# Attention columns reordered, one block transpose for the fifth block, and the output projection in three pieces of pixels

## The chip, the cores and the metric

The kernel runs on one core of a Trainium2 chip. The metric is the device time of one execution in microseconds, from the first to the last instruction and what little lies around it; lower is better. Engines are named as in the profile: PE is TensorE (PEld its weight loads), DVE VectorE, ACT ScalarE, POOL GpSimd, SP SyncE.

## The reference

A block of a segmentation network on x of shape 8 x 256 x 160 x 160, float32:

```python
q = prelu(bn(conv1x1(feature, q_w)), q_alpha)            # 256 -> 32 channels; k and val likewise
qr = q.transpose(0, 3, 2, 1).reshape(B * W, H, IC)
kr = k.transpose(0, 3, 1, 2).reshape(B * W, IC, H)
att = softmax(matmul(qr, kr), axis=-1)                    # one 160 x 160 matrix per image column
for w, d in ((d1_w, 1), (d2_w, 3), (d3_w, 5)):
    t = relu(bn(dconv(val, w, d)))                        # dilated 3x3, 32 -> 32 channels
    branches.append(matmul(att, t.transpose(0, 3, 1, 2).reshape(B * W, H, IC)))
res = concatenate(branches, axis=0).reshape(B, W, H, 3 * IC).transpose(0, 3, 2, 1)
out = prelu(bn(conv1x1(res, o_w)) + feature, o_alpha)     # 96 -> 256 channels
```

The branches are concatenated along the batch, and the reshape then mixes images: one image of `res` holds attended columns of several images. This is why the output work of an image can start only after three images have been attended.

## The kernel before, in words

Each of the 8 images goes through a **rows stage** and a **columns stage**. In the rows stage 16 chunks of x come in, `qkv` projects them to q, k and v (48 matmuls a chunk), ScalarE computes the leaking part (`leak`), VectorE adds and takes the maximum into `q_img`, `k_img` and `v_img` (`keep_qkv`, counted by `kept`), and twelve `conv` calls of the dilated convolutions follow; the first three are put among the chunks by the table `EARLY`. Their results go to `t_main` and, for the last 32 rows, to `t_rest`.

The **columns stage** has 40 steps; a step `u` treats four columns of the image, one in each quarter of the partitions. TensorE makes the scores of step u+1 into PSUM (`scores`, weights from `qdiag`, which GpSimd stages), VectorE takes row maxima (`row_max`), ScalarE the exponentials (`exponentials`, into `prob`). A column has 160 rows, that is 128 and a rest of 32: `turn_prob` turns the first 128 columns of the probabilities on TensorE (five pieces; ScalarE copies four, VectorE the last), and the rest of 32 is turned by VectorE into `pdiag`, whose off-diagonal blocks are zero, so that a matmul with all 128 partitions of `t_rest` picks one quarter. `attend` multiplies (20 matmuls with `pdiag`, 20 with `probT`), `normalise` divides and the result is stored to DRAM in three DMAs from ScalarE's queue (`store_attended`).

From image 3 on, each step also finishes 640 output pixels of an earlier image: SP loads attended values and x, `turn_z` turns, ScalarE copies (`keep_zc`), `project` multiplies with `wout`, VectorE adds x (`residual`), ScalarE computes `rbuf`, the relu of the negated sum (`negative_part`), VectorE finishes (`prelu_out`), and ScalarE's queue stores (`store_out`). The last three images' output work is a tail of its own.

Every engine's program is written out in order by hand; semaphores tie them, and the order of calls inside `columns` on each engine is the order of its queue. Nothing is scheduled by a tool. Most buffers of a step are double (`m = u % 2`); the PSUM banks are shared by hand:

```python
s_ps = [lo[:, 0], lo[:, 1]]
pt_ps = [lo[:, 2], lo[:, 3]]
pv_ps = hi[:, 0]
pr_ps = [hi[:, 1], hi[:, 2], hi[:, 3]]
turn_ps = [pr_ps[0], pr_ps[1]]
```

Of the kernel before, what the change touches and what calls it, by code (L numbers as in the profile page):

```python
# [13 lines left out]
IC = 32  # L14
# [27 lines left out]
EARLY = {10: 0, 11: 1, 12: 2}  # L42
# [49 lines left out]
def build(nc, x, wq, wk, wv, wd1, wd2, wd3, wo, bn_row, bn_col, alpha, out):  # L92
# [8 lines left out]
    with ExitStack() as ctx:  # L101
# [13 lines left out]
        ident = sb("ident", [128, 128])  # L115
        signed_quarter = sb("signed_quarter", [128, G])
# [26 lines left out]
        with ExitStack() as columns_stage:  # L143
# [3 lines left out]
            pdiag = sb("pdiag", [128, 2, NQ, 128], columns_stage)  # L147
# [7 lines left out]
        def carve(img, parts, at, count, n):  # L155
# [23 lines left out]
        PR_AT = ((1, 2), (0, 2))  # L179
        pr_pairs = [hi[:, 2:4, 0:2 * W], hi[:, 1:4:2, 0:2 * W]]  # L180
# [26 lines left out]
        pdiag_clear = sem("pdiag_clear")  # L207
        pdiag_done = sem("pdiag_done")
# [28 lines left out]
        CONSTS = 3 + G  # L237
# [4 lines left out]
                  s_done: 4, exp_done: NQ, pa_kept: 1, pt_kept: 1, pdiag_done: 1, pv_done: 2, o_kept: 1,  # L242
                  z_added: 4, z_done: 1, pr_done: 1, zt_turned: 2, zc_kept: 2,
# [6 lines left out]
        def _(sp):  # L250
# [46 lines left out]
            def load_for_proj(k, v, m):  # L297
# [8 lines left out]
                sp.wait_ge(z_added, (k * NCH + v) * 2 + 2)  # L306
# [59 lines left out]
        def _(pool):  # L366
# [10 lines left out]
            for t in (ident[:, :], signed_quarter[:, :]):  # L377
                const(pool.memset(t, 0.0))
            const(pool.affine_select(out=ident[:, :], in_=ident[:, :], compare_op=ALU.not_equal, fill=1.0,
                                     base=0, pattern=[[-1, 128]], channel_multiplier=1))  # L380
            for g in range(G):
                const(pool.memset(signed_quarter[IC * g:IC * g + IC, g:g + 1], 1.0))
            assert done[0] == CONSTS

            def stage_q(b, u, m):
# [6 lines left out]
                    ALU.mult).then_inc(q_staged, 1)  # L392

            def columns(b, k=None):
# [11 lines left out]
                pool.sem_inc(waited, 1)  # L406
# [13 lines left out]
        def _(pe):  # L420
# [56 lines left out]
            def rows_to_qkvt(b, k=None):  # L477
# [5 lines left out]
                if k is not None:  # L483
                    pe.wait_ge(z_added, k * (2 * NCH) + 4)
                    pe.wait_ge(zc_kept, k * (2 * NCH) + 2)
# [29 lines left out]
            def attend(b, u, m):  # L515
                U = b * NCH + u
                pe.wait_ge(pdiag_done, U + 2)
# [14 lines left out]
            def turn_z(V, k, i, m):  # L532
                pe.wait_ge(zt_in[m], (k * NH + i + 1) * 16)

                pe.wait_ge(z_added, V * 2 + 4)
# [454 lines left out]
```

## Time and profile before

| what | us |
|---|---|
| median of 3 timed runs (4403.34 to 4428.14) | 4419.69 |
| the profiled execution | 4387.16 |
| its span, first to last instruction | 4385.4 |
| PE busy in the span | 3744.4 (85%) |
| PEld busy | 2713.1 (62%) |
| DVE busy | 2624.3 (60%) |
| ACT busy | 1716.0 (39%) |
| POOL busy | 602.0 (14%) |

Busy is the time in which an engine had an instruction running. A share of the whole span is a mean over stages that have different limits, so it does not say which engine sets a stage's time; that is read in the rows of single steps.

### The profile page before, as it was taken

To read this page: it belongs to the slowest core of one execution; us is meant where nothing else is said; L and a number is where in the kernel's file an instruction comes from. 1 tells how busy PE (TensorE), PEld (TensorE's weight loads), DVE (VectorE), ACT (ScalarE), POOL (GpSimd) and SP (SyncE) were. 2 spreads that over 40 slices of the span, in tenths; PEclk is the share of its full clock that TensorE was granted. 3 is DMA by queue.
4 is the path that set the end of the run, shared out by engine and by line. 5 is a ranking of instruction groups with operands and counts; after the bars stand their busy time and mean duration, and the time that the engine had idled before them with its cause. 6 is when DMAs were issued, how large, how long until landed. Compare 5 with 4: busy or idle time off the path is not lost.

```text
span 4385.4 us, 167218 instructions
## 1 busy us (share of the span) xinstructions
PE 3744.4 (85%) x69312; PEld 2713.1 (62%) x69312; DVE 2624.3 (60%) x4844; ACT 1716.0 (39%) x3365; POOL 602.0 (14%) x352
## 2 busy tenths in 40 slices
PE   7997899889888888888888888888888988877877
PEld 3686478468646665466655666556664666655555
DVE  4285347428534886248852588526875268867877
ACT  3253234324323453234432344324443244534444
POOL 0041023004101220012200222002220022200000
PEclk9999999899999999999999999999999999988988
DMA  7114323421434777347773477725776157789999
GB/s 240 51 56 145 122 57 122 162 51 55 146 122 130 229 228 241 108 141 231 227 252 93 144 232 242 252 68 159 230 255 218 51 183 231 230 301 351 374 352 346
DMA packets 571356, 814.38 MB, mean 186 GB/s; under 512 B 67872, under 2 KB 406784, under 8 KB 570624
## 3 DMA queue, kind: packets, MB, share of 16 engines
q1 hardware_dynamic: 356864, 515.44, 37.3%
q10 hardware_dynamic: 213760, 288.39, 18.7%
q8 instruction: 555, 9.09, 0.9%
q14 instruction: 177, 1.45, 0.1%
HBM read 499.65 MB, written 288.36 MB: 180 GB/s over the span
## 4 chain that ended last, share of the span: by engine, by line
PE 45%; DVE 21%; issue 14%; DMA 8%; ACT 7%; ACTq 2%; DVEq 1%; POOL 0%; SPq 0%; POOLq 0%
PE lo L470 11%; PE hi L470 8%; PE hi L437 7%; DVE zbuf L742 6%; ACT rbuf L890 6%; DVE pdiag L718 5%; PE lo L500 5%; PE hi L441 4%; DMA out<-t_main 3%; PE hi L606 3%; PE hi L524 3%; DVE nmax L708 2%; DMA attended<-obuf 2%; PE hi L528 2%; DVE t_main L789 2%
## 5 line engine op out<-in xcount | busy, mean ns | idle before, releaser
L875 ACT ACTIVATE prob<-lo,nmax 128x160 f32<-128x160 f32 x1600 | 531.5, 402 | 769.3 <-DVE nmax L708 751.5
L388 POOL TENSOR_TENSOR qdiag<-q_img,signed_quarter 128x640 f32<-128x640 f32 x320 | 583.6, 1825 | 1338.4 <-PE lo L500 1338.3
L551 PE MATMUL hi<-zc,wout 97*128 97x320 f32 x1600 | 558.6, 453 | 218.7 <-DVE zbuf L742 202.7
L470 PE MATMUL lo<-v_img,wconv 32*32 32x320 f32 (+6 forms) x16128 | 493.1, 511 | 110.8 <-issue 60.2
L500 PE MATMUL lo<-k_img,qdiag 128*128 128x160 f32 x3200 | 528.2, 314 | 38.0 <-POOL qdiag L388 34.2
L500 PEld LDWEIGHTS lo<-k_img,qdiag 128*128 128x128 f32 x3200 | 461.9, 196 | 63.3 <-issue 41.6
L470 PEld LDWEIGHTS lo<-v_img,wconv 32*32 32x32 f32 x16128 | 334.1, 105 | 264.6 <-issue 203.7
L748 DVE SCALAR_TENSOR_TENSOR zbuf<-rbuf,unleak,zbuf 128x1280 f32<-128x1280 f32 x200 | 310.2, 1551 | 289.2 <-ACT rbuf L890 289.2
L551 PEld LDWEIGHTS hi<-zc,wout 97*128 97x128 f32 x1600 | 262.6, 192 | 353.8 <-DVE zbuf L742 301.6
L718 DVE STREAM_TRANSPOSE pdiag<-prob 32x160 f32<-32x160 f32 x1280 | 426.6, 333 | 13.3
L606 PE MATMUL hi<-k_img,wout 96*128 96x320 f32 x960 | 336.9, 501 | 102.4 <-ACT k_img L923 94.6
L821 ACT ACTIVATE leak<-hi,leakbias,alphas 128x400 f32<-128x400 f32 (+1 forms) x384 | 272.2, 712 | 360.3 <-DVE k_img L664 129.4
L524 PE MATMUL hi<-t_rest,pdiag 128*32 128x97 f32 x12800 | 347.4, 256 | 66.2 <-DVE obuf L730 66.2
L890 ACT ACTIVATE rbuf<-zbuf 128x1280 f32<-128x1280 f32 x200 | 254.4, 1272 | 340.3 <-DVE zbuf L742 317.0
L524 PEld LDWEIGHTS hi<-t_rest,pdiag 128*32 128x32 f32 x12800 | 276.0, 113 | 175.8 <-issue 172.4
L470 PE MATMUL hi<-v_img,wconv 32*32 32x480 f32 (+8 forms) x11520 | 353.9, 516 | 25.9 <-DVE v_img L670 14.6
L708 DVE TENSOR_REDUCE nmax<-lo 128x3 f32<-128x480 f32 (+1 forms) x640 | 337.0, 567 | 56.6 <-PE lo L500 51.8
L437 PE MATMUL hi<-xa,wqkv 128*32 128x400 f32 x3072 | 314.1, 527 | 44.8 <-DVE t_rest L653 21.0
L681 DVE TENSOR_SCALAR t_main<-lo,colbias 128x640 f32<-128x640 f32 (+1 forms) x48 | 82.8, 1725 | 445.3 <-PE lo L470 445.3
L528 PE MATMUL hi<-t_main,probT 128*32 128x97 f32 x12800 | 342.8, 254 | 2.9 <-issue 2.9
L742 DVE TENSOR_TENSOR zbuf<-hi,xbuf 128x640 f32<-128x640 f32 x400 | 328.3, 821 | 23.2 <-PE hi L551 8.8
L470 PEld LDWEIGHTS hi<-v_img,wconv 32*32 32x32 f32 x11520 | 246.6, 103 | 123.9 <-issue 77.7
(73 smaller groups left out, 4110.9 us busy)
## 6 DMA issues: line engine op xcount, KB each, us to landing
xa<-x SPq DMA_DIRECT2D x192, 800.0 KB, 7.1
xbuf<-x SPq DMA_DIRECT2D x200, 640.0 KB, 5.3
out<-zbuf ACTq DMA_DIRECT2D x200, 640.0 KB, 4.7
attended<-obuf ACTq DMA_DIRECT2D x960, 80.0 KB
t_main<-x SPq DMA_DIRECT2D x120, 640.0 KB, 9.5
out<-t_main ACTq DMA_DIRECT2D x120, 640.0 KB, 7.7
t_main<-x SPq DMA_DIRECT2D x64, 800.0 KB, 10.9
zt<-attended SPq DMA_DIRECT2D x200, 240.0 KB, 4.9
```

What stands on the lines that cost most here:

```text
L388: pool.tensor_tensor(qdiag[:, m].rearrange("c q (g p) -> c q g p", g=G), q_img[:, u, :].rearrange("c (p q) -> c q p", q=NQ).unsqueeze(2).t ...
L437: mm = pe.matmul(bank[IC * g:IC * g + IC, 0:PXQ], wqkv[:, t, n, :], rows[:, :, :, WG * g:WG * g + WG].rearrange("p n r w -> p r n w"), sta ...
L470: mm = pe.matmul(banks[IC * o:IC * o + IC, g, 0:rows * cols].rearrange("p (r w) -> p r w", r=rows)[:, r0:r1, c0:c1], wconv[IC * g:IC * g + ...
L500: mm = pe.matmul(s_ps[n][:, H * a:H * a + H], qdiag[:, m, q, :], k_img[:, u, :], start=True, stop=True)
L524: pe.matmul(pv_ps[IC * g:IC * g + IC, NV * q:NV * q + NV], pdiag[:, m, q, IC * g:IC * g + IC], t_rest[:, u, :], start=(q == 0), stop=False)
L528: mm = pe.matmul(pv_ps[IC * g:IC * g + IC, NV * q:NV * q + NV], probT[:, m, q, IC * g:IC * g + IC], t_main[:, WG * g + u, :], start=False, ...
L551: pe.matmul(pr_ps[PR_AT[n][f]][:, 0:2 * W], wout[:, 128 * f:128 * f + 128], zc[:, m, 2 * W * n:2 * W * n + 2 * W], start=True, stop=True). ...
L606: pe.matmul(tail_pr[2 * n + f][:, 0:2 * W], wout[0:NB, 128 * f:128 * f + 128], ring_zc[:, m % 2, 2 * W * n:2 * W * n + 2 * W], start=True, ...
L718: turned = dve.transpose(pdiag[part, m, :, part], prob[part, m, :, 128:H])
L742: dve.tensor_tensor(zbuf[:, m, :, rows], pr_pairs[n], xbuf[:, m, :, rows], ALU.add).then_inc(z_added, 1)
L875: act.activation(prob[:, m, q].rearrange("p (n c) -> p n c", n=NQ), s_ps[n][:, H * a:H * a + H].rearrange("p (c n) -> p n c", n=NQ), ACT.E ...
L890: act.activation(rbuf[:, :], zbuf[:, m].rearrange("p t n -> p (t n)"), ACT.Relu, scale=-1.0).then_inc(r_ready, 1)
```

## The change

On each engine the order of the calls in `columns` changes. TensorE does all of the projection, then `attend` of the step before, and turns the probabilities last, where it did the turning between the two halves of the projection. VectorE's last-tile copy and ScalarE's copy of the first tiles move to the start of the next step. The rest of 32 columns is turned by one VectorE transpose into `pcol` (128 partitions at once, 32 columns for each row set); in place of zeros in the weights, `t_rest` is now spread by GpSimd into `t_apart`, four copies, each masked to one quarter (`part_rest`, a new instruction in each of the 320 steps). The memset of `pdiag` goes. The projection's 640 pixels are done as 256 + 256 + 128, each piece of both channel halves in one PSUM bank, so that there are three residual additions of 512, 512 and 256 elements. The table `EARLY` puts each early convolution one chunk later.

```diff
-EARLY = {10: 0, 11: 1, 12: 2}
+EARLY = {11: 0, 12: 1, 13: 2}
...
+        PR_PARTS = ((0, 256), (256, 512), (512, R * W))
+        PR_AT = (2, 0, 1)
+        pr_parts = [pr_ps[a][:, 0:KT * (z - y)].rearrange("p (t n) -> p t n", t=KT) for a, (y, z) in zip(PR_AT, PR_PARTS)]
...
+            def part_rest(b, u, m):
+                U = b * NCH + u
+
+                pool.wait_ge(pv_done, U + 1)
+                pool.tensor_tensor(
+                    t_apart[:, m],
+                    t_rest[:, u, :].unsqueeze(1).to_broadcast([128, G, NV]),
+                    quarter[:, :].unsqueeze(2).to_broadcast([128, G, NV]),
+                    ALU.mult).then_inc(t_parted, 1)
...
-                pool.memset(pdiag[:, :, :, :], 0.0).then_inc(pdiag_clear, 1)
                 stage_q(b, 0, 0)
+                pool.wait_ge(rest_in, (b + 1) * (16 * G * G) + 16)
                 for u in range(WG):
                     if u + 1 < WG:
                         stage_q(b, u + 1, (u + 1) % 2)
+                    part_rest(b, u, u % 2)
...
-                        pe.matmul(pv_ps[IC * g:IC * g + IC, NV * q:NV * q + NV], pdiag[:, m, q, IC * g:IC * g + IC],
-                                  t_rest[:, u, :], start=(q == 0), stop=False)
+                        pe.matmul(pv_ps[IC * g:IC * g + IC, NV * q:NV * q + NV], pcol[:, m, q, :],
+                                  t_apart[:, m, g, :], start=(q == 0), stop=False)
...
+                y, z = PR_PARTS[n]
                 for f in range(KT):
-                    if n == 1 and f == 1:
-
-                        pe.wait_ge(z_added, V * 2 + 5)
-                    pe.matmul(pr_ps[PR_AT[n][f]][:, 0:2 * W], wout[:, 128 * f:128 * f + 128],
-                              zc[:, m, 2 * W * n:2 * W * n + 2 * W], start=True, stop=True).then_inc(pr_done, 1)
+                    mm = pe.matmul(pr_parts[n][:, f, :], wout[:, 128 * f:128 * f + 128], zc[:, m, y:z], start=True, stop=True)
+                mm.then_inc(pr_done, 1)
...
-                        project(k * NCH + u, 0, m)
-                    turn_prob(b * NCH + u, m)
-                    if k is not None:
-                        project(k * NCH + u, 1, m)
+                        for n in range(len(PR_PARTS)):
+                            project(k * NCH + u, n, m)
...
                     if u > 0:
                         attend(b, u - 1, 1 - m)
+                    turn_prob(b * NCH + u, m)
                 attend(b, WG - 1, 1)
...
-                for g in range(G):
-                    part = slice(IC * g, IC * g + IC)
-                    turned = dve.transpose(pdiag[part, m, :, part], prob[part, m, :, 128:H])
-                turned.then_inc(pdiag_done, 1)
+                dve.transpose(pcol[:, m], prob[:, m, :, 128:H]).then_inc(pcol_done, 1)
...
+                    if u > 0:
+                        keep_last_tile(U - 1, 1 - m)
                     if u + 1 < WG:
                         row_max(U + 1, 1 - m)
                     if k is not None:
-                        residual(k * NCH + u, k, u // 2, 0, m)
-                    keep_probT(U, m)
+                        for n in range(len(PR_PARTS)):
+                            residual(k * NCH + u, k, u // 2, n, m)
+                    turn_rest(U, m)
                     if k is not None:
-                        residual(k * NCH + u, k, u // 2, 1, m)
                         prelu_out(k * NCH + u, m)
...
+                    if u > 0:
+                        keep_first_tiles(U - 1, 1 - m)
                     if k is not None:
                         keep_zc(k * NCH + u, m)
...
-                    if u + 1 == WG:
-                        keep_first_tiles(U, m)
-                    else:
-                        exponentials(U + 1, 1 - m, lambda: keep_first_tiles(U, m))
+                    if u + 1 < WG:
+                        exponentials(U + 1, 1 - m)
```

How the queues stand before and after, first VectorE, one step of the columns stage in an image with output work. `nmax` are the row maxima, `zbuf<-hi,xbuf` the residual, `zbuf<-rbuf,unleak,zbuf` the prelu. Before:

```order
L708 TENSOR_REDUCE nmax<-lo 128x3 [waits s_done]
L707 REGISTER_ALU
L708 TENSOR_REDUCE nmax<-lo 128x2 [waits s_done]
L741 ISA [waits z_out1,xb_in1]
L742 TENSOR_TENSOR zbuf<-hi,xbuf 128x2x320 [waits pr_done]
L713 ISA
L718 STREAM_TRANSPOSE pdiag<-prob 32x5x32 [waits pv_done,exp_done]
L718 STREAM_TRANSPOSE pdiag<-prob 32x5x32 x3
L720 REGISTER_ALU
L721 COPY probT<-lo 128x128 [waits pt_done]
L741 REGISTER_ALU
L742 TENSOR_TENSOR zbuf<-hi,xbuf 128x2x320 [waits pr_done]
```

After, the same place, from the last-tile copy of the step before to the prelu:

```order
L732 COPY probT<-lo 128x128 [waits pt_done]
L719 ISA
L720 TENSOR_REDUCE nmax<-lo 128x3 [waits s_done]
L719 REGISTER_ALU
L720 TENSOR_REDUCE nmax<-lo 128x2 [waits s_done]
L748 ISA
...
L753 TENSOR_TENSOR zbuf<-hi,xbuf 128x2x256 [waits pr_done]
...
L753 TENSOR_TENSOR zbuf<-hi,xbuf 128x2x128 [waits pr_done]
L725 ISA
L728 STREAM_TRANSPOSE pcol<-prob 128x160 [waits pv_done,exp_done]
L757 REGISTER_ALU
L759 SCALAR_TENSOR_TENSOR zbuf<-rbuf,unleak,zbuf 128x1280 [waits r_ready]
```

The residuals now stand together, and the turning stands behind the last of them, directly ahead of the prelu.

ScalarE in the same steps, from the second part of the exponentials on. Before:

```order
L855 ACTIVATE probT<-lo 128x512 [waits pt_done]
L873 REGISTER_ALU
L875 ACTIVATE prob<-lo,nmax 128x160 [waits max_done]
L875 ACTIVATE prob<-lo,nmax 128x160
L864 ISA [waits o_kept]
L864 DMA attended<-obuf 4x32x160
...
L887 ISA
L890 ACTIVATE rbuf<-zbuf 128x1280 [waits z_done,z_added]
L884 ACTIVATE zc<-hi 96x320 [waits z_turned]
```

After:

```order
L888 ACTIVATE prob<-lo,nmax 128x160 [waits max_done]
L888 ACTIVATE prob<-lo,nmax 128x160
L877 ISA [waits o_kept]
L877 DMA attended<-obuf 4x32x160
...
L898 ISA
L901 ACTIVATE rbuf<-zbuf 128x1280 [waits z_done,z_added]
L868 ACTIVATE probT<-lo 128x512 [waits pt_done]
L895 ACTIVATE zc<-hi 96x320 [waits z_turned]
```

The copy of probT moved from among the exponentials to behind `rbuf`; the three stores of `attended` still stand between exponentials and `rbuf`.

GpSimd, after the change; before, the `qdiag` row alone repeats:

```order
L421 ISA
L391 ISA [waits rest_in]
L392 TENSOR_TENSOR qdiag<-q_img,signed_quarter 128x640 [waits s_done]
L402 TENSOR_TENSOR t_apart<-t_rest,quarter 128x388 [waits pv_done]
L391 ISA
L392 TENSOR_TENSOR qdiag<-q_img,signed_quarter 128x640 [waits s_done]
```

Between two stagings of q there is now one `t_apart`, which waits for an attention that has ended (`pv_done`).

## Rows read from the trace of the kernel before

**Rows 1.** The page's first line.
```profile
span 4385.4 us, 167218 instructions
```

**Rows 2.** One image's columns stage with output work: window, busy us, clock, DMA.
```profile
1375.00:1711.00 336.00, 282.55 (x4388) 222.58 (x4392) 255.09 (x479) 158.16 (x361) 78.44 (x41) 0.97 0.72 233
```

**Rows 3.** Timeline of one step of image 3: start, us, engine, instruction.
```profile
1502.51 1.05 DVE L708 TENSOR_REDUCE nmax<-lo 128x3 f32<-128x480 f32 x2
...
1503.47 0.82 DVE L742 TENSOR_TENSOR zbuf<-hi,xbuf 128x640 f32<-128x640 f32 x1
1503.73 0.56 ACTq L864 DMA_DIRECT2D attended<-obuf  x1
...
1504.04 0.61 ACT L855 ACTIVATE probT<-lo 128x512 f32<-128x512 f32 x1
1504.20 1.38 DVE L718 STREAM_TRANSPOSE pdiag<-prob 32x160 f32<-32x160 f32 x4
...
1505.08 1.04 PE L524 MATMUL hi<-t_rest,pdiag 128*32 128x97 f32 x40
1505.17 0.56 ACTq L864 DMA_DIRECT2D attended<-obuf  x1
1505.61 0.29 DVE L721 COPY probT<-lo 128x128 f32<-128x128 f32 x1
...
1505.93 0.82 DVE L742 TENSOR_TENSOR zbuf<-hi,xbuf 128x640 f32<-128x640 f32 x1
...
1506.79 1.27 ACT L890 ACTIVATE rbuf<-zbuf 128x1280 f32<-128x1280 f32 x1 [1.58 <-DVE zbuf L742]
...
1506.88 0.76 PE L540 MATMUL hi<-ident,zt 80*96 80x80 f32 x8
...
1507.48 1.56 PE L500 MATMUL lo<-k_img,qdiag 128*128 128x160 f32 x10
...
1507.97 0.74 ACT L884 ACTIVATE zc<-hi 96x320 f32<-96x320 f32 x2
1508.10 1.55 DVE L748 SCALAR_TENSOR_TENSOR zbuf<-rbuf,unleak,zbuf 128x1280 f32<-128x1280 f32 x1 [1.34 <-ACT rbuf L890]
...
1508.88 1.24 PE L551 MATMUL hi<-zc,wout 97*128 97x320 f32 x4
1509.12 1.98 POOL L388 TENSOR_TENSOR qdiag<-q_img,signed_quarter 128x640 f32<-128x640 f32 x1 [5.87 <-PE lo L500]
...
1509.96 0.60 PE L508 MATMUL lo<-ident,prob 128*128 128x128 f32 x4
...
1510.48 1.05 DVE L708 TENSOR_REDUCE nmax<-lo 128x3 f32<-128x480 f32 x2
```

**Rows 4.** Timeline of one step of image 0, TensorE's rows.
```profile
281.52 1.63 PE L500 MATMUL lo<-k_img,qdiag 128*128 128x160 f32 x10
...
283.62 1.04 PE L524 MATMUL hi<-t_rest,pdiag 128*32 128x97 f32 x40
...
285.43 1.62 PE L500 MATMUL lo<-k_img,qdiag 128*128 128x160 f32 x10
```

**Rows 5.** Waits (us in total, times, longest), and one chunk's projections in the timeline.
```profile
PE lo L470 <- DVE v_img L670: 50.1, 24, 2.2
...
1763.01 2.89 PE L437 MATMUL hi<-xa,wqkv 128*32 128x400 f32 x32
...
1765.71 1.96 PE L441 MATMUL hi<-xa,wqkv 128*32 128x500 f32 x16
```

**Rows 6.** GpSimd's memset: ns min/median/max, first and last start.
```profile
L407 POOL MEMSET pdiag<- x8: 1215/1219/1233, 220.3 to 3523.7; 128x1280 f32 x8
```

**Rows 7.** Timeline near the end of image 3's columns stage, ScalarE.
```profile
1676.11 3.95 ACTq L864 DMA_DIRECT2D attended<-obuf  x1
1680.23 1.27 ACT L890 ACTIVATE rbuf<-zbuf 128x1280 f32<-128x1280 f32 x1 [6.11 <-issue]
```

**Rows 8.** GpSimd's qdiag: ns min/median/max, first and last start.
```profile
L388 POOL TENSOR_TENSOR qdiag<-q_img,signed_quarter x320: 1580/1979/2120, 221.6 to 3817.0; 128x640 f32<-128x640 f32 x160
```

More of the change, by code:

```diff
@@ L115, in build @@
         ident = sb("ident", [128, 128])
+        quarter = sb("quarter", [128, G])
         signed_quarter = sb("signed_quarter", [128, G])
@@ L146, in build @@
             probT = sb("probT", [128, 2, FIRST + 1, 128], columns_stage)
-            pdiag = sb("pdiag", [128, 2, NQ, 128], columns_stage)
+            pcol = sb("pcol", [128, 2, NQ, IC], columns_stage)
+            t_apart = sb("t_apart", [128, 2, G, NV], columns_stage)
             obuf = sb("obuf", [128, 2, ND, NQ * IC], columns_stage)
@@ L375, in const @@
                 pool.wait_ge(consts, done[0])
-            for t in (ident[:, :], signed_quarter[:, :]):
+            for t in (ident[:, :], quarter[:, :], signed_quarter[:, :]):
                 const(pool.memset(t, 0.0))
@@ L380, in _ @@
                                      base=0, pattern=[[-1, 128]], channel_multiplier=1))
-            for g in range(G):
-                const(pool.memset(signed_quarter[IC * g:IC * g + IC, g:g + 1], 1.0))
+            for t in (quarter, signed_quarter):
+                for g in range(G):
+                    const(pool.memset(t[IC * g:IC * g + IC, g:g + 1], 1.0))
             assert done[0] == CONSTS
@@ L709, in row_max, with turn_rest, keep_last_tile @@
                                       AX_X, ALU.max, negate=True).then_inc(max_done, 1)
-            def keep_probT(U, m):
+            def turn_rest(U, m):
                 dve.wait_ge(exp_done, U * NQ + 2 * NQ)
                 dve.wait_ge(pv_done, U + 1)
-                for g in range(G):
-                    part = slice(IC * g, IC * g + IC)
-                    turned = dve.transpose(pdiag[part, m, :, part], prob[part, m, :, 128:H])
-                turned.then_inc(pdiag_done, 1)
+                dve.transpose(pcol[:, m], prob[:, m, :, 128:H]).then_inc(pcol_done, 1)
+            def keep_last_tile(U, m):
                 dve.wait_ge(pt_done, U * 2 + 2)
@@ L739, in residual @@
                     dve.wait_ge(z_out[m], (k * NH + i) * 16 + 16)
-                rows = slice(2 * W * n, 2 * W * n + 2 * W)
-                dve.wait_ge(pr_done, V * 4 + (2 * n + 3))
-                dve.tensor_tensor(zbuf[:, m, :, rows], pr_pairs[n], xbuf[:, m, :, rows],
+                part = slice(*PR_PARTS[n])
+                dve.wait_ge(pr_done, V * 3 + (n + 2))
+                dve.tensor_tensor(zbuf[:, m, :, part], pr_parts[n], xbuf[:, m, :, part],
                                   ALU.add).then_inc(z_added, 1)
@@ L868, in store_out, with exponentials @@
                 act.dma_start(out_rows[(3 * k) % B, :, :, v * (R * W):(v + 1) * (R * W)], zbuf[:, m]).then_inc(z_out[m], 16)
-            def exponentials(U, m, between=None):
+            def exponentials(U, m):
                 for q in range(NQ):
@@ L877, in exponentials @@
                                    bias=nmax[:, m, q:q + 1]).then_inc(exp_done, 1)
-                    if q == SQ - 1 and between is not None:
-                        between()
             def keep_zc(V, m):
```

33 lines of the change are left out of this document (16 added, 17 removed).

## The prediction, made before the change was timed

> **What bounds the kernel now.** The page gives a span of 4385.4 us [rows 1]. A mean over stages with different limits says little, so I read a table by stage next and then the timeline of single steps, in which one sees what each engine's next start waits for. The program has three kinds of stretch: per image a rows stage (projections and convolutions), per image a columns stage of 40 steps, and the tail of three images. The tail is not touched. In the columns stage of images 0 to 2 there is no output work; a step lasts 285.43 - 281.52 = 3.91 us and TensorE goes from scores to turning to attention and back to scores without a hole [rows 4]. TensorE sets that stage. In images 3 to 7 each step also finishes 640 output pixels, and one image takes about 336 us [rows 2].
>
> There a step lasts 1510.48 - 1502.51 = 7.97 us [rows 3], and VectorE's starts close it without a hole but one. With R = 1502.51, the start of the row maxima: first residual R+0.96, four turnings +1.69, last-tile copy +3.10, second residual +3.42, then a wait until ScalarE has written rbuf (start +4.28), prelu +5.59, normalising, next maxima +7.97. So VectorE and ScalarE's rbuf, one after the other, are the loop. TensorE's own work in a step is 0.60 + 1.40 (turn z, scores, by their starts), 2.13 for the projection, 0.55 for five turnings, 1.80 and a 0.15 change of tile for the attention: 6.63 us.
>
> The profiled execution took 4387.2 us; the median of the timed runs is 4419.7, 32.5 higher. I make the sum against 4387.2 and carry the difference over.
>
> **The early convolutions.** Each early convolution now stands one chunk of rows later, and still needs only the chunk it needed. Before, TensorE came to it while VectorE was still keeping that very chunk: 24 waits (three per image), 50.1 us [rows 5]. After, a chunk of projections lies between, 2.70 + 1.96 = 4.66 us of TensorE work by the rows of one chunk, against a longest wait of 2.2: the wait is covered. ScalarE and VectorE finish the extra chunk under the convolution. Chunk 11 of x must come sooner, straight after chunks 9 and 10, as chunk 10 had to before: I allow 3 us. Gain 47 us; bounds 30 and 50.
>
> **The memset.** It stood on GpSimd ahead of the first qdiag, without which TensorE can't begin the stage; 8 times 1.22 us [rows 6]: gain 10. At the end of each image the last attention no longer has another attention between it and the last turning, and the last-tile copy (0.29) stands ahead of it: loss 3.
>
> **The step of images 3 to 7.**
> - One 128x160 turning replaces four of 32x160 at 0.35 from start to start. No row has 128 partitions; it lies between 0.33 (same 160 elements in each partition) and 1.38 (all four). It now stands behind the last residual, where VectorE waits for rbuf at least 1.3 us, so either costs nothing. Without that cover it would cost 0.33.
> - Three residuals (512, 512, 256 elements) replace two of 640 at 0.82. By their starts 640 elements take 0.73; scaled with the elements (my estimate, with a small fixed part) 0.60 and 0.60, and 0.42 for the last with its end; at most 0.73, 0.73 and 0.82. They end at R+2.58 (at most R+3.24).
> - What is late next is ScalarE. Its queue holds the three stores of attended between the exponentials and rbuf. The first store begins at R+1.22, just after the second maximum, the third at R+2.66 and ends at R+3.22 [rows 3]. At the end of an image a store of 3.95 us ended at 1680.06 and rbuf started at 1680.23 [rows 7]: the instruction behind a store waits for it. Before, this was over 1 us before the residuals' end and cost nothing. Now rbuf starts at R+3.39, not R+2.61. So the split of the residuals is hidden too.
> - From there as before: prelu 1.31 after rbuf's start, 2.38 from there to the instruction behind the normalising, and the last-tile copy 0.32: a loop of 3.39 + 1.31 + 2.38 + 0.32 = 7.40 us.
> - GpSimd gets a second instruction per step, t_apart, 388 elements, right behind it the next qdiag (640). qdiag takes 1.58 at least, and 1.98 in these steps [rows 3, 8]. t_apart: 0.96 by elements, at most 1.58; I take 1.0. It is released by the attention's end, not by the scores as qdiag was.
> - The row of 1.98 shows that GpSimd and VectorE hinder each other: it starts 1.02 into prelu, and is 0.40 longer than at its shortest, of 0.53 for which they overlap. Prelu is VectorE's only frequent instruction with both inputs in SBUF. No row has the opposite order, prelu arriving while GpSimd runs. The bounds are no delay and prelu waiting for the qdiag to end. In the new step it arrives so: at period 7.40 attention ends at R+2.8, t_apart runs to 3.9, qdiag to 5.5, and prelu is due at 4.70. I take the full wait, since the same pair in the other order was nearly fully held. By the Trainium skill, "SBUF — State Buffer", section "Who interferes with whom", the one that starts first holds the shared port for the whole instruction and the other blocks; by it the sum would be this one too, without it the first rival.
> - The wait then feeds back: a later prelu delays R, thus attention is earlier against R. The loop is closed over two steps: prelu to next maxima 2.70; maxima to rbuf 3.39; rbuf to the copies of probT and zc and the projection 1.17 + 0.48 + 0.74 + 0.17 = 2.56; projection and attention 2.13 + 0.15 + 1.88 = 4.16; GpSimd 0.08 + 1.0 + 1.59 + 0.03 = 2.70. That is 15.51 for two steps, 7.75 each. TensorE's 6.63 fits.
> - Projection: columns stay 1280 x 2 passes; x4 of 320 columns take 1.08 from start to start, so 2.16 before. Turnings of 128 columns go at 0.11, so 128-column pieces are no dearer per column. Cost nothing; an attention row of 97x32 keeps its shape.
>
> Gain 7.97 - 7.75 = 0.22 per step. The first and last steps of an image have other limits (stores that queue); I count 180 of 200: 40 us.
>
> **The step of images 0 to 2.** Same instructions on TensorE: 3.91 stays. GpSimd needs 2.6 of 3.91. The closest cover is the probT copy, now first in ScalarE's step behind the three stores. With S the start of scores, the first six of ten score matmuls are done, and the maxima start, near S+1.1 (an estimate from 1.56 for all ten); the stores are through 3.39 later, the copy ends another 0.61 later, at S+5.1; attention wants it at S + 3.91 + 1.46 = S+5.37. Slack 0.25; cost nothing, and this cover is thin.
>
> **Sum:** 47 + 10 - 3 + 40 = 94. 4387.2 - 94 = 4293; against the median 4419.7 - 94 = 4326.
>
> **The rivals.**
> - *Prelu is not held* (VectorE reads on while GpSimd runs). Then 7.40 holds: 0.57 x 180 = 103, with 54 from elsewhere 157: 4263. For it: prelu is 1.55 with GpSimd's qdiag starting inside it; against: it never met this order.
> - *The stores don't hold rbuf*, or are issued sooner. Then rbuf is at R+2.61, the VectorE loop is 6.62 and TensorE's 6.63 becomes the bound: 1.3 x 180 = 234, in all 288: 4132; if prelu is held as well, (15.51 - 0.78) / 2 = 7.37, in all 162: 4258. Rows 7 speak against it.
> - *t_apart costs as much as qdiag.* 16.1 / 2 = 8.05, 0.08 worse than now: -14 + 54 = 40 gained: 4380.
> - *Slower: the stores' issue gets longer*, because loads and stores come denser. At 0.72 each now. With d each the step is 7.40 + 3(d - 0.72) or 7.75 + 1.5(d - 0.72), and in images 0 to 2 some 105 steps wait 3(d - 0.72) - 0.25. At d = 1.0: 8.24, +0.27 x 180 = 49, and 0.59 x 105 = 62, less 54: 57 slower, 4477. It decides from d = 0.93 up. For it: stores of 3.95 where prefetches crowd [rows 7]; against: 0.56 in all rows of the plain steps, at 0.72 DMA share [rows 2].
>
> **How the numbers follow.** Forecast 0.45; prelu not held 0.22; stores don't hold rbuf 0.08 (half at 4132); dear t_apart 0.13; slower 0.08; early convolutions gain nothing (4373) 0.04. The time is 4326. The range 4245 to 4390 leaves out the deep half case, the slower one and edges of the others. Change by 0.5% (22 us) is about what a measurement of this kernel tells from none. Faster 0.83, within 0.07, slower 0.10: the cases at 4380 and 4373 are still faster by more, but near the edge.
>
> **What would show it.** The wait of early convolutions for v_img gone from TensorE's waits; rbuf starting 0.17 behind the third store and no longer named by the residual; prelu starting as a qdiag ends, later than 1.31 behind rbuf's start; a period of 7.75 in images 3 to 7 and 3.91 in images 0 to 2; t_apart near 1.0. The forecast is wrong if prelu starts 1.31 behind rbuf in all steps, if rbuf overtakes the stores, or if the short steps rise above 3.91.

## The result and the profile after

| | before | after |
|---|---|---|
| median of the timed runs, us | 4420.19 (4403.34 to 4428.14, 4 runs) | 4236.36 (4223.69 to 4251.02, 4 runs) |
| the profiled execution, us | 4387.16 | 4244.04 |

The ratio is 0.959, with a 95% interval of 0.9545 to 0.9635: 4.1% faster, 181 us of 4420, give or take 20. Forecast were 4326 us, a gain of 94, and a range from 4245. The direction was right; the size was off by half, and the time lies 9 us below the range. The interval of the gain reaches from 161 to 201 us: its lower end would lie inside the range (a gain of 175 at 4245), the forecast's 94 is far outside.

The page after, its first line, to be read with [rows 1]:

```profile
span 4242.1 us, 168578 instructions
```

A step of image 3 after the change, from the timeline (start, us, engine, instruction), as [rows 3] were before. It begins 0.2 us ahead of the row maxima at R = 1504.40:

```profile
1504.20 0.28 DVE L732 COPY probT<-lo 128x128 f32<-128x128 f32 x1
1504.40 1.05 DVE L720 TENSOR_REDUCE nmax<-lo 128x3 f32<-128x480 f32 x2
...
1505.37 1.61 DVE L753 TENSOR_TENSOR zbuf<-hi,xbuf 128x512 f32<-128x512 f32 x3
1505.46 1.04 PE L539 MATMUL hi<-t_apart,pcol 128*32 128x97 f32 x40
1505.62 0.56 ACTq L877 DMA_DIRECT2D attended<-obuf  x1
...
1506.35 1.26 ACTq L877 DMA_DIRECT2D attended<-obuf  x2
1506.89 0.33 DVE L728 STREAM_TRANSPOSE pcol<-prob 128x160 f32<-128x160 f32 x1
...
1507.44 0.83 POOL L402 TENSOR_TENSOR t_apart<-t_rest,quarter 128x388 f32<-128x388 f32 x1 [5.41 <-PE hi L543]
...
1507.78 1.27 ACT L901 ACTIVATE rbuf<-zbuf 128x1280 f32<-128x1280 f32 x1 [1.16 <-DVE zbuf L753]
...
1508.23 1.60 POOL L392 TENSOR_TENSOR qdiag<-q_img,signed_quarter 128x640 f32<-128x640 f32 x1
...
1509.09 2.10 DVE L759 SCALAR_TENSOR_TENSOR zbuf<-rbuf,unleak,zbuf 128x1280 f32<-128x1280 f32 x1 [1.86 <-ACT rbuf L901]
...
1510.23 2.44 PE L564 MATMUL hi<-zc,wout 97*128 97x256 f32 x12 [0.25 <-ACT zc L895]
...
1512.21 1.04 DVE L720 TENSOR_REDUCE nmax<-lo 128x3 f32<-128x480 f32 x2
```

The residuals end at R+2.58, the last store's issue at R+3.21, and rbuf starts at R+3.38. The profile names the residual as rbuf's releaser (1.16), but that had been done for 0.8 us; it was the store ahead in ScalarE's own queue. Prelu starts 1.31 behind rbuf and lasts 2.10, where before the change it lasted 1.55 in all 200 cases: it arrived while GpSimd's qdiag was running. The wait lies inside prelu's record; its start stays 1.30 to 1.33 behind rbuf's in all 200 steps. This step takes 7.81 us. The next rows are a step of 7.18, whose prelu begins 0.07 ahead of the end of qdiag and is not held, and behind it the beginning of the next held one:

```profile
1515.38 1.62 POOL L392 TENSOR_TENSOR qdiag<-q_img,signed_quarter 128x640 f32<-128x640 f32 x1
...
1515.63 1.27 ACT L901 ACTIVATE rbuf<-zbuf 128x1280 f32<-128x1280 f32 x1 [1.21 <-DVE zbuf L753]
...
1516.93 1.55 DVE L759 SCALAR_TENSOR_TENSOR zbuf<-rbuf,unleak,zbuf 128x1280 f32<-128x1280 f32 x1 [1.90 <-ACT rbuf L901]
...
1518.08 2.44 PE L564 MATMUL hi<-zc,wout 97*128 97x256 f32 x12 [0.95 <-ACT zc L895]
...
1519.39 1.05 DVE L720 TENSOR_REDUCE nmax<-lo 128x3 f32<-128x480 f32 x2
...
1522.43 0.83 POOL L402 TENSOR_TENSOR t_apart<-t_rest,quarter 128x388 f32<-128x388 f32 x1 [5.43 <-PE hi L543]
...
1524.07 2.10 DVE L759 SCALAR_TENSOR_TENSOR zbuf<-rbuf,unleak,zbuf 128x1280 f32<-128x1280 f32 x1 [1.86 <-ACT rbuf L901]
```

So the steps alternate here: one held, one not. Twenty-eight steps of image 3, from the first of these two starts to the second, average 7.49 us:

```profile
1377.42 1.05 DVE L720 TENSOR_REDUCE nmax<-lo 128x3 f32<-128x480 f32 x2
1587.04 1.04 DVE L720 TENSOR_REDUCE nmax<-lo 128x3 f32<-128x480 f32 x2
```

Before, the same 28 steps (1415.58 to 1637.36) averaged 7.92. The forecast had 7.75 and 7.97. Over 28 such steps in each of images 3 to 7, 140 in all, prelu is longer than 1.6 us in 91 and lasts 1.82 on average: 0.27 above its own 1.55.

The two instructions of GpSimd over the whole execution (ns min/median/max), to be read with [rows 8]; the new one is cheaper than the 1.0 us taken for it:

```profile
L392 POOL TENSOR_TENSOR qdiag<-q_img,signed_quarter x320: 1578/1604/2851, 214.6 to 3670.5; 128x640 f32<-128x640 f32 x160
```
```profile
L402 POOL TENSOR_TENSOR t_apart<-t_rest,quarter x320: 827/834/1975, 217.7 to 3684.7; 128x388 f32<-128x388 f32 x160
```

Images 0 to 2, TensorE's rows of one step, against [rows 4]: the step is 286.00 - 282.14 = 3.86 us, 0.05 less than before, and attention still follows without a hole. The thin cover of the probT copy held: in the next step the copy ends at 287.32, and attention starts at 287.52, a slack of 0.20 where the forecast had 0.25.

```profile
282.14 1.52 PE L514 MATMUL lo<-k_img,qdiag 128*128 128x160 f32 x10
...
283.59 1.04 PE L539 MATMUL hi<-t_apart,pcol 128*32 128x97 f32 x40
...
285.40 0.66 PE L522 MATMUL lo<-ident,prob 128*128 128x128 f32 x4
...
286.00 1.52 PE L514 MATMUL lo<-k_img,qdiag 128*128 128x160 f32 x10
```

Here is where the 143 us between the two profiled executions lie, by the starts of the row maxima: from the first to the last maxima of an image, the five images with output work take 1555.2 us before and 1465.3 after (-90), the other three 496.7 and 492.3 (-4); between images, and ahead of the first, 1782.2 and 1724.2 (-58); behind the last maxima, mostly the tail that the change doesn't touch, 551.2 and 560.3 (+9).

### The profile page after: what moved, and what is told of

The parts are those of the page before. It is cut to its first block, busy times and chain, and to the rows that moved or that the text cites. A ratio compares the mean times of both kernels' runs of the same rounds, so it can differ in the third digit from the quotient of the medians.

```text
span 4242.1 us, 168578 instructions
## 1 busy us (share of the span) xinstructions
PE 3736.8 (88%) x70112; PEld 2831.7 (67%) x70112; DVE 2317.2 (55%) x4084; ACT 1726.9 (41%) x3365; POOL 785.1 (19%) x669
## 4 chain that ended last, share of the span: by engine, by line
PE 45%; issue 16%; ACTq 10%; ACT 9%; DVE 9%; DMA 8%; DVEq 1%; POOL 0%; SPq 0%; POOLq 0%
PE lo L484 11%; ACTq L877 8%; PE hi L484 8%; PE hi L451 7%; ACT rbuf L901 6%; PE hi L455 5%; PE lo L514 4%; PE hi L618 3%; DVE nmax L720 3%; DMA attended<-obuf 3%; DMA out<-t_main 3%; PE hi L539 2%; ACT prob L888 2%; PE hi L543 2%; DVE t_main L802 2%
## 5 line engine op out<-in xcount | busy, mean ns | idle before, releaser
L564 PE MATMUL hi<-zc,wout 97*128 97x256 f32 (+1 forms) x2400 | 502.1, 360 | 143.8 <-ACT zc L895 143.8
L564 PEld LDWEIGHTS hi<-zc,wout 97*128 97x128 f32 x2400 | 420.0, 195 | 233.5 <-ACT zc L895 188.4
L759 DVE SCALAR_TENSOR_TENSOR zbuf<-rbuf,unleak,zbuf 128x1280 f32<-128x1280 f32 x200 | 356.5, 1783 | 399.6 <-ACT rbuf L901 399.6
L484 PE MATMUL lo<-v_img,wconv 32*32 32x320 f32 (+8 forms) x16128 | 482.9, 500 | 63.7 <-issue 63.7
L392 POOL TENSOR_TENSOR qdiag<-q_img,signed_quarter 128x640 f32<-128x640 f32 x320 | 519.0, 1623 | 8.5 <-PE lo L514 8.3
L402 POOL TENSOR_TENSOR t_apart<-t_rest,quarter 128x388 f32<-128x388 f32 x320 | 269.0, 841 | 1234.0 <-PE hi L543 1234.0
L539 PE MATMUL hi<-t_apart,pcol 128*32 128x97 f32 x12800 | 342.5, 254 | 58.7 <-DVE probT L732 43.1
L539 PEld LDWEIGHTS hi<-t_apart,pcol 128*32 128x32 f32 x12800 | 272.6, 112 | 105.9 <-issue 83.2
L753 DVE TENSOR_TENSOR zbuf<-hi,xbuf 128x512 f32<-128x512 f32 (+1 forms) x600 | 323.6, 591 | 18.7 <-PE hi L564 12.7
L618 PEld LDWEIGHTS hi<-k_img,wout 96*128 96x128 f32 x960 | 198.2, 217 | 187.3 <-DVE t_main L796 88.1
```

Source lines behind the costliest of these rows:

```text
L392: pool.tensor_tensor(qdiag[:, m].rearrange("c q (g p) -> c q g p", g=G), q_img[:, u, :].rearrange("c (p q) -> c q p", q=NQ).unsqueeze(2).t ...
L484: mm = pe.matmul(banks[IC * o:IC * o + IC, g, 0:rows * cols].rearrange("p (r w) -> p r w", r=rows)[:, r0:r1, c0:c1], wconv[IC * g:IC * g + ...
L539: pe.matmul(pv_ps[IC * g:IC * g + IC, NV * q:NV * q + NV], pcol[:, m, q, :], t_apart[:, m, g, :], start=(q == 0), stop=False)
L564: mm = pe.matmul(pr_parts[n][:, f, :], wout[:, 128 * f:128 * f + 128], zc[:, m, y:z], start=True, stop=True)
L618: pe.matmul(tail_pr[2 * n + f][:, 0:2 * W], wout[0:NB, 128 * f:128 * f + 128], ring_zc[:, m % 2, 2 * W * n:2 * W * n + 2 * W], start=True, ...
L759: dve.scalar_tensor_tensor(out=z, in0=rbuf[:, :], scalar=unleak[:, 3:4], in1=z, op0=ALU.mult, op1=ALU.add).then_inc(z_done, 1)
```

## The experiments

Means of a step are over the same 28 steps in each of images 3 to 7 (140 steps), unless a row is shown. Theory 1 is the forecast's mechanism: ScalarE's stores hold rbuf, and GpSimd holds prelu where it comes first. "Ratio" is to the kernel before on the same chip, with its 95% interval; such an interval is 17 to 31 us wide, and a difference between two medians is no surer than that.

**The changed kernel again**, unaltered, beside the kernel before.

> The changed kernel itself, unaltered, beside the kernel before on one chip. It fixes the yardstick for the next three. Both theories: ratio 0.959 again (0.954 to 0.964); in images 3 to 7 the step alternates between 7.14 and 7.81 us, mean 7.48.

Measured: 4232.07 us, ratio 0.9617 (0.9587 to 0.9646), mean step 7.49. It is the yardstick for the next three, which ran beside it.

**GpSimd's qdiag first.**

```diff
                 stage_q(b, 0, 0)
+                stage_q(b, 1, 1)
                 pool.wait_ge(rest_in, (b + 1) * (16 * G * G) + 16)
                 for u in range(WG):
-                    if u + 1 < WG:
-                        stage_q(b, u + 1, (u + 1) % 2)
+                    if u + 2 < WG:
+                        stage_q(b, u + 2, u % 2)
                     part_rest(b, u, u % 2)
```

> Only the order on GpSimd is altered: the qdiag of step u+2, which needs only scores, goes ahead of t_apart, which needs an attention that ends later. So only t_apart (0.83 us) lies between the attention's end and the prelu. Theory 1 (prelu is held by a GpSimd instruction that was there first, qdiag of 1.61 us, in every other step): t_apart ends near R+3.6, prelu is due at R+4.69, so prelu is 1.55 us everywhere, the step is 7.14 in all steps of images 3 to 7, and the time is 45 to 65 us (1.1 to 1.5%) below the changed kernel's. Theory 2 (the alternation and the long prelus come from elsewhere, such as DMA writes or an accounting of the profile): steps stay 7.14 and 7.81, no change.

Measured: 4203.00 us, ratio 0.9538 (0.9509 to 0.9566), 29 us below the yardstick. One and a half steps of its timeline:

```profile
1500.11 1.55 DVE L760 SCALAR_TENSOR_TENSOR zbuf<-rbuf,unleak,zbuf 128x1280 f32<-128x1280 f32 x1 [1.86 <-ACT rbuf L902]
...
1501.09 2.03 POOL L392 TENSOR_TENSOR qdiag<-q_img,signed_quarter 128x640 f32<-128x640 f32 x1 [1.79 <-PE lo L515]
...
1505.61 0.84 POOL L402 TENSOR_TENSOR t_apart<-t_rest,quarter 128x388 f32<-128x388 f32 x1 [2.50 <-PE hi L544]
...
1507.40 1.55 DVE L760 SCALAR_TENSOR_TENSOR zbuf<-rbuf,unleak,zbuf 128x1280 f32<-128x1280 f32 x1 [1.89 <-ACT rbuf L902]
```

Prelu is 1.55 again and it is qdiag that waits (2.03), as before the change. The alternation of 7.14 and 7.81 is gone: steps are 7.15 and 7.26, mean 7.22. The five columns stages are 43 us shorter than after the change, of which the medians show 29, for parts that the edit doesn't touch differ between executions (the last section). Theory 1 holds in its mechanism: prelu lasts 1.55 in all 140 steps. Theory 2 falls. The size missed: 45 to 65 were expected, and 29 measured.

**ScalarE's rbuf first.**

```diff
-                    if u > 1:
-                        store_attended(b, u - 2, m)
                     if k is not None:
                         negative_part(k * NCH + u, m)
+                    if u > 1:
+                        store_attended(b, u - 2, m)
```

> Only ScalarE's order is altered: rbuf goes ahead of the three stores of attended. Theory 1 (the stores' issue holds rbuf, which starts at R+3.38 where the last residual ends at R+2.6): rbuf starts near R+2.63, and since the hold of prelu by GpSimd stays, the step falls by about half of 0.75, to near 7.1: 60 to 80 us below the changed kernel. Theory 2 (rbuf waits for the residuals, not for the stores): no change, or some 20 us slower where the stores, now later, hold the copy of probT and zc.

Measured: 4142.50 us, ratio 0.9401 (0.9375 to 0.9427), 90 below the yardstick, mean step 6.91, where 60 to 80 and a step near 7.1 were expected. The stores did hold rbuf: it now starts 0.03 us behind the last residual's end (median), where it started 0.17 behind the third store and 0.81 behind the residual. Six instructions of two steps show what the hold looks like now:

```profile
1500.25 0.84 POOL L402 TENSOR_TENSOR t_apart<-t_rest,quarter 128x388 f32<-128x388 f32 x1 [3.34 <-PE hi L543]
1500.30 2.14 DVE L759 SCALAR_TENSOR_TENSOR zbuf<-rbuf,unleak,zbuf 128x1280 f32<-128x1280 f32 x1 [1.10 <-ACT rbuf L901]
...
1501.05 2.85 POOL L392 TENSOR_TENSOR qdiag<-q_img,signed_quarter 128x640 f32<-128x640 f32 x1
...
1506.88 0.84 POOL L402 TENSOR_TENSOR t_apart<-t_rest,quarter 128x388 f32<-128x388 f32 x1 [2.98 <-PE hi L543]
...
1507.68 1.59 POOL L392 TENSOR_TENSOR qdiag<-q_img,signed_quarter 128x640 f32<-128x640 f32 x1
...
1507.79 2.83 DVE L759 SCALAR_TENSOR_TENSOR zbuf<-rbuf,unleak,zbuf 128x1280 f32<-128x1280 f32 x1 [1.09 <-ACT rbuf L901]
```

In the second step prelu came 0.11 behind qdiag's start and took 1.28 longer than alone. In the first prelu came 0.05 behind `t_apart` (2.14 instead of 1.55), and then the qdiag behind `t_apart` took 2.85 instead of 1.59: whichever starts first keeps the other out. In 136 of the 140 steps prelu is now longer than 1.6 us.

**Both.** The edits are the two above.

> Both edits, GpSimd's qdiag first and ScalarE's rbuf first. Theory 1: the loop of VectorE and ScalarE becomes 7.14 - 0.75 = 6.39, below TensorE's own 6.63 per step, so TensorE sets the step, 6.7 to 6.9 us: 110 to 150 us below the changed kernel. Theory 2: no more than the better of the two alone.

Measured: 4145.45 us, ratio 0.9407 (0.938 to 0.9434), 87 below the yardstick, mean step 6.85: no better than rbuf first alone. The step lies in the expected 6.7 to 6.9, but the time does not fall by the expected 110 to 150; what came is theory 2's outcome, no more than the better of the two. The timeline shows that qdiag first no longer keeps prelu free: with rbuf early, prelu is due just when `t_apart` starts, and it is longer than 1.6 us in 134 of the 140 steps.

```profile
1511.29 0.83 POOL L402 TENSOR_TENSOR t_apart<-t_rest,quarter 128x388 f32<-128x388 f32 x1 [3.21 <-PE hi L544]
1511.34 2.13 DVE L760 SCALAR_TENSOR_TENSOR zbuf<-rbuf,unleak,zbuf 128x1280 f32<-128x1280 f32 x1 [1.10 <-ACT rbuf L902]
```

That hold isn't what keeps the step up: the kernel with `pdiag` and rbuf first, further down, has none and nearly the same step. TensorE has hardly any slack left. The windows of the 28 steps of image 3, the changed kernel first, then this one (window, length, then TensorE, its loads, VectorE, ScalarE and GpSimd busy, clock, DMA share, GB/s):

```profile
1377.40:1587.10 209.70, 193.69 (x3226) 173.60 (x3224) 154.50 (x282) 110.03 (x252) 67.23 (x56) 1.00 0.74 244
```
```profile
1364.00:1556.00 192.00, 189.90 (x3224) 173.12 (x3223) 158.50 (x283) 113.43 (x252) 68.51 (x57) 1.00 0.83 266
```

TensorE is idle for 16 of 210 us in the first and for 2 of 192 in the second. From the start of one scores to the next it takes 6.63 us at the least, just what the forecast counted for its own work, so a step of 6.85 leaves 0.22 to win by anything but less work on TensorE. With rbuf first alone it was 0.28.

**The early convolutions alone**, in the kernel before.

```diff
-EARLY = {10: 0, 11: 1, 12: 2}
+EARLY = {11: 0, 12: 1, 13: 2}
```

> The kernel before with one part of the change alone: each early convolution one chunk later. Theory 1: TensorE's 24 waits for v_img (50.1 us) go, nothing takes their place but at most 3 us for x of chunk 11: 40 to 50 us faster than before (ratio 0.989 to 0.991). Rival: the wait moves to the next projections or to x, no change.

Measured: 4340.36 us, ratio 0.985 (0.9822 to 0.9879): 66 us faster, 53 to 79 by the interval. In the list of what the convolutions' matmuls and weight loads waited for, the 24 waits for `v_img` are gone; eight of 1.8 us, ahead of the fourth convolution, stay as they were:

```profile
  DVE v_img L670: 14.6, 8
```

**The short residual in the middle**, in the changed kernel.

```diff
-        PR_PARTS = ((0, 256), (256, 512), (512, R * W))
+        PR_PARTS = ((0, 256), (256, 384), (384, R * W))
```

> The changed kernel with the projection in 256+128+256 pixels, so that the last residual is 512 elements long and ends 0.2 to 0.3 us later, near R+2.9. Theory 1 (the stores hold rbuf until R+3.38): covered, step unchanged, time within 0.3% of the changed kernel. Rival (the short last residual is what lets rbuf start early): 0.27 x 180 = 45 us slower.

Measured: 4239.41 us, ratio 0.9622 (0.9602 to 0.9642), mean step 7.49, as the changed kernel. But this was no test: in its timeline the three residuals still end at R+2.58 (1504.37, 1505.34 + 1.61), since they run back to back and their sum doesn't depend on the order. The expected 0.2 to 0.3 us later end was an error of mine. It shows that the last residual's size is of no account, not that 0.3 us more would be hidden.

**Four transposes in the new place**, in the changed kernel.

```diff
-                dve.transpose(pcol[:, m], prob[:, m, :, 128:H]).then_inc(pcol_done, 1)
+                for g in range(G):
+                    part = slice(IC * g, IC * g + IC)
+                    turned = dve.transpose(pcol[part, m], prob[part, m, :, 128:H])
+                turned.then_inc(pcol_done, 1)
```

> The changed kernel with four 32-partition transposes into pcol instead of one, in the same place. Theory 1 (the transposes' own 1.0 us is hidden behind the last residual, the gain came from taking them out from between the residuals): they run from R+2.6 to R+4.0, prelu is due at R+4.69, so no change in images 3 to 7, and none in images 0 to 2. Rival (fewer transposes are the gain): up to 1.0 x 200 us slower.

Measured: 4234.33 us, ratio 0.9603 (0.9584 to 0.9623), mean step 7.49. In the timeline the four are there at full length and end at 1506.78, ahead of a prelu that starts at its old distance from rbuf:

```profile
1505.40 1.38 DVE L730 STREAM_TRANSPOSE pcol<-prob 32x160 f32<-32x160 f32 x4
1506.32 1.27 ACT L904 ACTIVATE rbuf<-zbuf 128x1280 f32<-128x1280 f32 x1 [1.19 <-DVE zbuf L756]
...
1507.62 1.55 DVE L762 SCALAR_TENSOR_TENSOR zbuf<-rbuf,unleak,zbuf 128x1280 f32<-128x1280 f32 x1 [0.85 <-ACT rbuf L904]
```

One transpose for four brings nothing here. That the place behind the residuals is what helps is read from the timeline, where VectorE no longer turns between two residuals; no run puts the transposes back there.

**The old fifth block in the new order**: `pdiag` for `pcol`, no `t_apart`.

```diff
                         stage_q(b, u + 1, (u + 1) % 2)
-                    part_rest(b, u, u % 2)
+                    if u == 0:
+                        pool.sem_inc(waited, 1)
+                        pool.memset(pdiag[:, :, :, :], 0.0).then_inc(pdiag_clear, 1)
...
-                        pe.matmul(pv_ps[IC * g:IC * g + IC, NV * q:NV * q + NV], pcol[:, m, q, :],
-                                  t_apart[:, m, g, :], start=(q == 0), stop=False)
+                        pe.matmul(pv_ps[IC * g:IC * g + IC, NV * q:NV * q + NV], pdiag[:, m, q, IC * g:IC * g + IC],
+                                  t_rest[:, u, :], start=(q == 0), stop=False)
...
-                dve.transpose(pcol[:, m], prob[:, m, :, 128:H]).then_inc(pcol_done, 1)
+                for g in range(G):
+                    part = slice(IC * g, IC * g + IC)
+                    turned = dve.transpose(pdiag[part, m, :, part], prob[part, m, :, 128:H])
+                turned.then_inc(pcol_done, 1)
```

> The changed kernel with the old form of the fifth block in the new order: four transposes into a zeroed pdiag, in the place of the one transpose (its memset behind the second qdiag), and no t_apart on GpSimd. Theory 1 (the masked form brings nothing, and costs the hold of prelu, since qdiag is late only behind t_apart): prelu 1.55 us throughout, step 7.14 in all steps of images 3 to 7, 50 to 65 us below the changed kernel, ratio to the kernel before 0.946 to 0.951. Rival (one transpose for four is part of the gain): slower than the changed kernel by up to 1.0 x 180 us, or the same.

Measured: 4193.42 us, ratio 0.9517 (0.9488 to 0.9545), mean step 7.24. The changed kernel's two ratios, 0.959 and 0.9617, lie above that interval: the masked form costs 0.7 to 1.0%, as much as qdiag first gives back (0.9538, mean step 7.22). Prelu is 1.55 in all 140 steps. The expected step of 7.14 was that of the short steps alone, and the ratio of at most 0.951 was just missed.

**The same with rbuf first.** The edit on ScalarE is the one above.

> The same with ScalarE's rbuf ahead of the three stores. Theory 1: neither the stores nor GpSimd hold anything, the loop of VectorE and ScalarE would be 6.4 and TensorE sets the step at 6.5 to 6.65 in all steps (the two kernels with rbuf first alternated between 6.52 and 7.1, mean 6.85 to 6.9): 40 to 55 us below the kernel with both edits, ratio 0.929 to 0.933. Rival (the four transposes, 1.38 us, now have a wait of 1.1 us only for cover and lengthen the VectorE loop by 0.3): step 6.7, 20 to 30 us below.

Measured: 4141.56 us, ratio 0.9393 (0.9358 to 0.9428), mean step 6.84. The theory's number and the rival's both missed: neither 6.5 to 6.65 nor 6.7 was reached, though prelu is 1.55 throughout:

```profile
L751 DVE SCALAR_TENSOR_TENSOR zbuf<-rbuf,unleak,zbuf 128x1280 f32<-128x1280 f32 x200 | 310.3, 1551 | 10.5
```

Something else took the place of the hold. VectorE now waits oftener for stores of `attended` to land: 85 times and 139.3 us, where the changed kernel did so 35 times and 66.9 us, and the kernels with rbuf first and with both edits 44 times and 108 and 110 us (waits: us in total, times, longest):

```profile
DVE obuf L733 <- DMA attended<-obuf: 139.3, 85, 4.9
```

The trace tells the two limits apart. In most steps TensorE goes at its own 6.63, scores to scores:

```profile
1502.18 1.56 PE L504 MATMUL lo<-k_img,qdiag 128*128 128x160 f32 x10
...
1508.81 1.56 PE L504 MATMUL lo<-k_img,qdiag 128*128 128x160 f32 x10
```

That is also the median of the 140 steps. The mean of 6.84 comes mostly from a few: of the 23 us that TensorE waits ahead of the projection (beyond the 1.40 from scores to projection when it doesn't wait), 20 lie in the 24 steps that wait over 0.4 us, and each of these has a VectorE wait for a store to land in the 9 us ahead of it, against 34 of the other 116. One of them:

```profile
1407.26 0.66 DVE L733 TENSOR_TENSOR obuf<-hi,rden 128x480 f32<-128x480 f32 x1 [1.01 <-DMA attended<-obuf]
...
1409.97 1.62 DVE L745 TENSOR_TENSOR zbuf<-hi,xbuf 128x512 f32<-128x512 f32 x3 [0.89 <-DMA out<-zbuf]
...
1415.09 2.44 PE L553 MATMUL hi<-zc,wout 97*128 97x256 f32 x12 [1.24 <-ACT zc L889]
```

The DMA engines' share in image 3 (1366 to 1600 us) is 0.84, from 0.74 after the change. That late stores make these steps long is argued from this order in time; no run takes the stores away. The three kernels with rbuf first (alone, with qdiag first, and with `pdiag`) are alike within their intervals; they are the fastest of the study, 6% below the kernel before.

**The kernel before again**, with a profile.

> The kernel before, unaltered, with a profile on this chip, as a yardstick for base_early's profile and for how far profiled executions differ between chips: theory 1 takes the 33 us between the first profile (4387) and the timed median (4420) for such a difference, so the steps' periods (3.91, 7.85 and 7.97) stay and only the tail, where DMA sets the pace, differs.

Measured: 4423.13 us for the profiled execution, the runs beside it 4398.74 to 4414.30; mean step 7.92, as in the first profile. The stretch behind the last maxima is 576.2 us where it was 551.2, and the stretches between images 1793.1 where they were 1782.2. These 36 us are all of the difference between 4387 and 4423. The expectation named the tail alone; the rows stages differ too.

## Why the prediction was wrong, step by step

**The step of images 3 to 7** is the step of the prediction that failed, by its size. The forecast took 0.22 us per step and 40 us in all; the profiles show 0.43 and 90. Its mechanism was there in its parts: rbuf 0.17 behind the third store at R+3.38 (said 3.39), prelu held by a qdiag that stood behind `t_apart`, and a loop closed over two steps. Two of its signs failed as they were worded. Prelu's start was to move later than 1.31 behind rbuf, and 1.31 in all steps was to mean that the forecast is wrong; it starts 1.30 to 1.33 behind in all of them, and the hold shows in its length. And the profile still names the residual as rbuf's releaser. Mis-sized were:

- The loop without a hold. The forecast's 7.40 was 2.70 from prelu's start to the next maxima; unheld it is 2.46 here (1516.93 to 1519.39). Qdiag first, which has no hold, runs at 7.22 on average. That is 0.18 less.
- Two thirds of that, 0.12, is the copy of the last tile. Its price of 0.32 was the distance between two VectorE instructions of the old order; ahead of the maxima the distance is 0.20.
- The rest, about 0.05, is the kind of step. Before, steps alternate between 7.85 and 7.97 and the mean is 7.92; 7.40 was put together from one of the longer kind, with 2.38 from prelu to the next maxima; in the step ahead of it, from this start to R = 1502.51, it is 2.27. I should have divided a long stretch by its count. The same reading made the baseline 0.05 too high, so this part cancels in the gain.

```profile
1500.24 1.55 DVE L748 SCALAR_TENSOR_TENSOR zbuf<-rbuf,unleak,zbuf 128x1280 f32<-128x1280 f32 x1 [1.34 <-ACT rbuf L890]
```

- The hold. The forecast had 0.35 a step (7.75 - 7.40). The changed kernel's 7.49 against 7.22 is 0.27. `t_apart` costs 0.83, not 1.0, and prelu gets through 0.19 before qdiag's recorded end (1509.09 + 2.10 - 1.55 = 1509.64, qdiag ends at 1509.83).
- The count of steps. The forecast took its gain for 180 steps; 0.43 times 180 is 78 of the 90 us. The 140 counted steps gained 60 us, and the other 55 distances of these images, the first and last steps, 30: they were taken to gain little and gained more each.

In one line: 7.75 less 0.12 for the copy, 0.05 for the kind of step and 0.08 for the hold is 7.50, and the mean is 7.49.

The loop over two steps, piece by piece as forecast and as measured in the timeline: prelu's release to maxima 2.70 and 2.57; maxima to rbuf 3.39 and 3.42; rbuf to projection 2.56 and 2.45; projection to attention's end 4.16 and 4.27; GpSimd until prelu's release 2.70 and 2.28. The sums are 15.51 and 14.99; the two steps shown take 7.81 + 7.18 = 14.99.

**The early convolutions** were worth 66 us (53 to 79), not 47. The 50.1 us of waits did go. By the profiles, the stretches between images shrank by 53 us against the first profile of the kernel before and by 64 against the second, so up to 11 us of the excess are no more than the difference between executions of one kernel. The upper bound of 50 was too tight; what gave the rest beyond the 50.1 us stays open.

**Memset and ends of images.** The forecast was -10 + 3 = -7. The stretches between images are 5 us shorter after the whole change (1724.2) than with the early convolutions alone (1729.5). That agrees with 7, but it can't be told from none: the second profile of the changed kernel has 1711.5 there, 13 us less than the first.

**Images 0 to 2:** no change forecast, 0.05 us a step measured, 4 us. **Projection and residuals:** nothing was forecast for the three pieces, and no run takes them back alone. **One transpose for four:** nothing, as said, and shown by the four in its place.

**Holding of prelu.** The forecast took the full wait, from a row of the opposite order, and gave 0.22 to the rival that prelu isn't held. The rival's mechanism is out: prelu lasted 2.10 in the changed kernel where qdiag was first, and 1.55 in all 140 counted steps once it was not (qdiag first, and `pdiag` without `t_apart`). Its time of 4263 was nearer to the truth than the forecast's, but that is luck: both rested on the same dear loop of 7.40. The Trainium skill, "SBUF — State Buffer", section "Who interferes with whom", says that issue order decides who blocks; the trace agrees in both directions, prelu 2.10 for 1.55 behind a qdiag and qdiag 2.03 for 1.59 behind a prelu. The wait ends some 0.2 us ahead of the holder's recorded end, not at it.

**The stores.** The rival that they don't hold rbuf is out as well: putting rbuf first gave 90 us, against 29 for qdiag first. That was the larger of the two brakes, and it is the one that the profile doesn't name. The slower rival, a longer issue, didn't come: a store's issue takes 0.56 to 0.59 in the step shown and next to it, and from the first's start to the third's end it is 1.99 us, as the 2.00 before.

**The range.** The errors of the copy, of the hold, of the count of steps and of the convolutions all lay on one side, and the range left no room for all of them together; 4245 was the edge, and 4236 was measured. Step (90), convolutions (66), ends (5) and images 0 to 2 (4) make 165, which the 181 give or take 20 include; the terms come from different pairs of executions, and the 16 between them are not explained.

## What to carry to other kernels

Take the period of a loop from a long stretch, the first and last start with their count, not from one step: steps can alternate (7.85 and 7.97 before, 7.14 and 7.81 after), and a gain of a few per cent of a step is as large as that. When work is taken out of one engine's loop, go through the other engines' queues in order and ask what stands ahead of the instruction that ends the loop; here three store issues on ScalarE and a GpSimd instruction took back about as much as was gained, and moving one call (rbuf ahead of the stores) was worth 90 us more. Before adding up what several brakes cost, count the work of the next engine in line: TensorE's own 6.63 was known, and with rbuf first only 0.28 a step stood above it. An instruction that moves work to an idle engine is not free where that engine can hold another one back: the masked fifth block saved 1.0 us of hidden transposes and cost 0.27 us a step.

## What the runs showed of the hardware

VectorE's prelu and GpSimd's qdiag and `t_apart`, which all read both inputs from SBUF, exclude each other here in the order of their start, nearly for the whole length: prelu 1.55 became 2.10, 2.14 and 2.83 when it came 0.86, 0.05 and 0.11 us behind a GpSimd instruction, and qdiag 1.59 became 2.03 and 2.85 in the reverse case. In the three cases prelu's own 1.55 begins 0.19 to 0.20 us ahead of the GpSimd instruction's recorded end.

The issue of a store holds the instruction behind it on ScalarE's queue: rbuf starts 0.17 us behind the third store's end, and 0.03 behind the residual's once the stores stand behind it.

The stretch behind the last maxima, almost all of it the tail, which no edit here touches, differs between the two executions of the kernel before by 25 us (551.2 and 576.2), nearly as much as qdiag first is worth. Windows of 527 and 528 us from the end of the first and the second profile of the kernel before (TensorE, its loads, VectorE, ScalarE, GpSimd busy; granted clock; DMA share; GB/s):

```profile
3858.00:4385.00 527.00, 410.29 (x1920) 283.08 (x1920) 414.79 (x600) 234.23 (x360) 0.00 (x0) 0.88 1.00 355
```
```profile
3893.00:4421.00 528.00, 426.42 (x1861) 290.31 (x1859) 407.81 (x586) 231.33 (x350) 0.00 (x0) 0.83 0.97 343
```

The second moved 343 GB/s instead of 355, at a granted clock of 0.83 instead of 0.88, and its last stretch was 25 us longer. The step periods, in contrast, repeated within 0.01 us (7.92 twice, 7.49 twice), and are the sharper measure of an edit inside a step.
